# New instruction orders, an unsplit first half of z, and four output evictions on VectorE in a graph-LSTM kernel

### Which function is being tuned?

```python
h = relu(einsum('ts,bsh->bth', adj, x @ Wg0 + bg0))
h = relu(einsum('ts,bsh->bth', adj, h @ Wg1 + bg1))
for p in range(1, 5):
    nw = T // p
    wins = h[:, :nw * p, :].reshape(B * nw, p, H)
    last = lstm_last(Wih[p-1], Whh[p-1], bih[p-1], bhh[p-1], wins)   # p steps, gates i f g o
    h = h.at[:, arange(nw) * p + p - 1, :].set(last.reshape(B, nw, H))
x = layernorm(x + h)
g = einsum('bjf,kfo->kbjo', x, W)
y = diag(adj) * g[0] + triu(adj, 1) @ g[1] + tril(adj, -1) @ g[2] + bias
out = layernorm(x + y)
```

### What does the change do?

All five lists are reordered. The first half of chunk 0's z is copied in fp32, a quad of four batches at a time (`zf`), into `y`, and `gh/0.0` multiplies it with the unsplit Wg0, one matmul a bank in place of three. The loads of Wg0 are issued ahead of the second half of x. ScalarE's first instruction is a sigmoid of one column. In the last chunk (`DUAL`) VectorE makes the eviction of batches 3, 7, b and f (`eg`) in place of ScalarE. The starts and ends of the lists, and the code:

```diff
+DUAL = (CHUNKS - 1,)
 "SP":
-        ld/.adj xf/0.0 xg/0.0 xg/0.1 ld/.bg ld/.w ld/.l1 ld/.2 xg/1.0 xg/1.1 ld/.3 ld/.4 ld/.post xt/0. xg/2.0
+        ld/.adj xf/0.0 xg/0.0 ld/.bg ld/.w xg/0.1 ld/.l1 ld/.2 xg/1.0 ld/.3 xg/1.1 ld/.4 ld/.post xt/0. xg/2.0
...
 "PE":
-        gz/0.0:01 b0/.:2 b1/.:3 gh/0.0:01 gz/0.1:23 gy/0.0:01 gh/0.1:23 gk/0.0:01 gy/0.1:23 gz/1.0:45 gk/0.1:23
-        x/0.100:670 gh/1.0:45 gz/1.1:23 x/0.102:167 x/0.101:045 x/0.103:230 gy/1.0:45 gh/1.1:67 wp/.:1 gk/1.0:45
+        gz/0.0:01 b0/.:2 gh/0.0:01 b1/.:3 gz/0.1:45 gy/0.0:01 gh/0.1:45 gk/0.0:01 gz/1.0:23 gy/0.1:45 x/0.100:670
+        x/0.101:123 gk/0.1:01 gh/1.0:23 gz/1.1:45 x/0.103:670 x/0.102:123 gy/1.0:01 gh/1.1:23 wp/.:6 gk/1.0:01
...
 "ACT":
-        ez/0.0 wh/.2 ez/0.1 wh/.3 ek/0.0 wh/.4 ez/1.0 ek/0.1 act/0.100g act/0.100i act/0.100o ez/1.1 th/0.100
+        zf/0.0 zf/0.1 ez/0.1 wh/.2 wh/.3 ek/0.0 ez/1.0 wh/.4 act/0.100g act/0.100i act/0.100o act/0.101g act/0.101i
...
-        sq/7.4 sq/7.5 ev/7.6 ev/7.7 ev/7.4 ev/7.5 sq/7.3 sq/7.2 sq/7.0 sq/7.1 ev/7.3 ev/7.2 ev/7.0 ev/7.1 sq/7.c
-        sq/7.d sq/7.e sq/7.f ev/7.d ev/7.c ev/7.f ev/7.e sq/7.b sq/7.a sq/7.8 sq/7.9 ev/7.a ev/7.b ev/7.8 ev/7.9
+        sq/6.8 sq/6.9 sq/6.a ev/6.9 ev/6.8 ev/6.a ev/6.b sq/7.6 sq/7.4 sq/7.7 sq/7.5 ev/7.6 sq/7.3 ev/7.4 ev/7.5
+        sq/7.0 sq/7.1 sq/7.2 ev/7.0 ev/7.1 ev/7.2 sq/7.c sq/7.d sq/7.f sq/7.e ev/7.d ev/7.c ev/7.e sq/7.9 sq/7.b
+        sq/7.a sq/7.8 ev/7.a ev/7.8 ev/7.9
 "DVE":
...
+        eg/7.7 vv/6.84 uh/7.c4 ss/6.84 o/6.c4 ul/7.c4 rr/7.44 o/6.84 vv/7.44 ss/7.44 eg/7.3 rr/7.04 o/7.44 vv/7.04
+        ss/7.04 eg/7.f rr/7.c2 rr/7.e2 vv/7.c2 o/7.04 ss/7.c2 eg/7.b vv/7.e2 rr/7.a2 ss/7.e2 vv/7.a2 o/7.c2 ss/7.a2
+        rr/7.82 o/7.e2 vv/7.82 ss/7.82 o/7.a2 o/7.82
...
+def by_dve(chunk, b):
+    return chunk in DUAL and b % QUAD == QUAD - 1
...
         @block.scalar
+            act.wait_ge(masks_made, 3)
+            nc.scalar.activation(ssq1[:, 0:1], root_eps[:, 0:1], ACT.Sigmoid)
...
+                elif kind == "zf":
+                    q = int(what)
+                    if q == 0:
+                        act.wait_ge(first_quad, 1)
+                    elif at := fresh("gcn_sums", ("gz", 0, "0")):
+                        act.wait_ge(S["gcn_sums"], at)
+                    nc.scalar.activation(y[:, q * QUAD:(q + 1) * QUAD, :],
+                                         gcn_bank(("gz", 0, "0"))[:, q * QUAD:(q + 1) * QUAD, :],
+                                         ACT.Copy).then_inc(S["zf_ready"], 1)
...
+                elif kind == "eg":
+                    b = int(what, 16)
+                    q, slot = b // QUAD, quad_slot(c, b // QUAD)
...
+                    nc.vector.tensor_scalar(gs[:, slot, b % QUAD, 0:3, :].rearrange("t k d -> t (k d)"), sums[:, 0:3 * D],
+                                            rstd1[:, b:b + 1], None, ALU.mult)
+                    nc.vector.tensor_scalar(gs[0:T - 1, slot, b % QUAD, 3, :], sums[0:T - 1, 3 * D:4 * D],
+                                            rstd1[0:T - 1, b:b + 1], None, ALU.mult).then_inc(S["g_dve_ready"], 1)
...
                     if kind == "gh":
                         for k, bank in enumerate(BANKS[token]):
                             some = slice(k * QUAD, (k + 1) * QUAD)
+                            if (c, half) == (0, 0):
+                                if at := fresh("zf_ready", ("zf", 0, str(k))):
+                                    pe.wait_ge(S["zf_ready"], at)
+                                last = nc.tensor.matmul(ps[:, bank, :], wg0_sb[:, :], y[:, some, :], start=True, stop=True)
+                                continue
                             nc.tensor.matmul(ps[:, bank, :], wg0_hi[:, :], z_hi[:, some, :], start=True, stop=False)
...
+                            if kind == "gz" and (c, half, j) == (0, 0, QUAD - 1):
+                                last.then_inc(first_quad, 1)
```

More of the change, by code:

```diff
@@ new lines @@
+        gy/1.1:23 gh/2.0:45 gk/1.1:23 gz/2.1:45 x/0.301:701 x/0.300:623 x/1.102:704 gy/2.0:67 x/0.311:5123
+        x/0.310:0467 r/0.310 r/0.311 x/1.103:046 gk/2.0:01 x/0.320:5723 r/0.320 x/0.321:4601 r/0.321 x/1.200:572
+        x/1.201:346 gh/2.1:01 x/0.400:573 gz/3.0:01 x/1.211:2465 r/1.211 x/0.410:7301 r/0.410 x/1.210:2465 r/1.210
+        x/0.420:7301 r/0.420 x/1.300:246 x/1.301:573 x/2.100:012 x/0.430:4576 x/1.310:3012 r/1.310 r/0.430
+        x/1.311:3012 r/1.311 x/1.320:4576 r/1.320 x/2.101:301 gy/2.1:67 gh/3.0:01 w/0.4:2 w/0.5:3 w/0.6:4 w/0.2:5
@@ new lines @@
+        gy/4.0:01 x/3.103:453 gk/4.0:01 x/3.102:267 x/2.400:453 gh/4.1:01 x/3.201:264 gz/5.0:01 gy/4.1:23
+        x/2.410:7564 r/2.410 gk/4.1:23 x/3.200:017 x/3.211:5640 x/2.420:1237 r/2.420 x/4.100:123 r/3.211
+        x/2.430:7564 r/2.430 x/3.210:1023 x/4.102:756 r/3.210 x/4.101:410 x/4.103:234 a/0.c4:7 w/1.6:5 w/1.5:6
+        w/1.7:1 w/1.4:0 a/0.84:2 x/3.300:347 x/3.301:152 w/1.2:0 w/1.3:6 w/1.1:3 w/1.0:4 a/1.44:7 w/1.e:1 w/1.d:5
+        w/1.f:6 x/4.200:037 w/1.c:4 a/1.04:0 w/1.9:3 x/3.310:7610 r/3.310 w/1.8:2 w/1.b:5 w/1.a:4 x/4.210:7610
@@ new lines @@
+        r/4.210 x/3.311:3245 x/3.320:7610 r/3.311 r/3.320 x/4.300:324 x/4.201:756 x/3.321:1302 r/3.321 gh/5.0:45
+        x/4.310:7613 r/4.310 gz/5.1:45 x/4.211:0276 x/3.400:134 r/4.211 x/4.320:5134 r/4.320 x/3.410:0276 r/3.410
+        x/4.301:513 gy/5.0:67 gh/5.1:01 a/1.c4:4 x/3.420:2536 x/4.311:7014 r/4.311 r/3.420 w/2.7:7 w/2.6:2 w/2.4:3
+        x/4.321:0145 r/4.321 x/3.430:6270 r/3.430 x/4.400:145 gk/5.0:01 gz/6.0:45 gy/5.1:67 w/2.5:2 x/5.100:016
+        x/4.410:7014 r/4.410 x/5.101:523 gk/5.1:01 a/1.84:6 w/2.0:7 w/2.1:4 x/4.420:5230 r/4.420 x/5.102:164
@@ new lines @@
+        x/5.103:752 w/2.3:3 x/4.430:0164 r/4.430 x/5.200:752 x/5.201:016 w/2.2:7 a/2.44:2 w/2.d:6 w/2.f:4 w/2.c:5
+        x/5.210:0137 r/5.210 x/5.211:2560 r/5.211 x/5.300:137 w/2.e:2 a/2.04:5 w/2.b:6 w/2.9:3 x/5.301:017 w/2.8:2
+        x/5.310:4501 r/5.310 w/2.a:7 a/2.c4:2 x/5.311:3450 r/5.311 w/3.5:1 w/3.7:4 w/3.4:5 w/3.6:0 gh/6.0:23
+        gz/6.1:67 a/2.84:1 w/3.3:0 w/3.1:5 w/3.0:4 w/3.2:6 a/3.44:7 x/5.320:1235 r/5.320 w/3.d:4 w/3.f:2 w/3.c:3
+        gy/6.0:01 w/3.e:5 x/5.321:7630 r/5.321 a/3.04:1 w/3.9:2 w/3.8:3 w/3.b:4 w/3.a:5 gk/6.0:01 gh/6.1:67
@@ new lines @@
+        gz/7.0:23 x/5.400:540 x/6.101:167 x/6.100:523 x/5.410:4016 r/5.410 gy/6.1:23 gh/7.0:01 a/3.c4:7 w/4.4:6
+        w/4.7:5 x/5.420:4230 r/5.420 w/4.6:1 gk/6.1:23 w/4.5:7 a/3.84:4 gz/7.1:01 x/5.430:5462 r/5.430 x/6.102:370
+        gy/7.0:23 w/4.1:1 w/4.0:0 w/4.3:5 x/6.103:467 gh/7.1:23 gk/7.0:01 x/6.200:467 gy/7.1:23 x/7.101:401
+        x/7.100:672 x/6.210:3401 gk/7.1:67 r/6.210 x/6.201:236 x/7.103:740 x/7.102:123 x/6.300:674 x/6.211:1026
+        r/6.211 x/7.201:374 x/6.310:1026 r/6.310 x/7.200:374 x/6.301:102 x/7.211:6374 r/7.211 x/6.320:1026 r/6.320
@@ new lines @@
+        x/6.311:3741 r/6.311 w/4.2:0 x/7.210:2637 r/7.210 a/4.04:2 x/6.321:4105 r/6.321 w/4.8:4 w/4.9:1 x/7.301:637
+        x/7.300:205 w/4.a:6 w/4.b:3 a/4.44:4 x/7.311:1720 x/6.400:546 r/7.311 x/7.310:3546 r/7.310 x/6.410:1720
+        x/7.321:3546 r/7.321 r/6.410 x/7.320:3546 r/7.320 w/4.c:7 w/4.e:5 w/4.d:4 w/4.f:6 x/6.420:1203 r/6.420
+        x/7.400:476 a/4.c4:2 w/5.6:3 w/5.5:5 w/5.4:4 w/5.7:2 x/6.430:1076 r/6.430 x/7.410:5432 r/7.410 a/4.84:1
+        w/5.3:0 w/5.2:7 w/5.1:6 w/5.0:5 a/5.44:4 w/5.f:3 w/5.e:2 w/5.d:1 w/5.c:0 a/5.04:7 w/5.b:6 w/5.8:2
@@ new lines @@
+        act/1.103g act/0.311o act/1.103i th/0.311 act/1.103o th/1.103 ek/2.0 act/0.320g act/0.320i act/0.320f
+        act/0.320o th/0.320 act/0.321g act/0.321i act/0.321f act/0.321o act/1.200g th/0.321 act/1.200i act/1.201g
+        act/1.200o act/1.201i th/1.200 act/1.201o th/1.201 act/0.400g act/0.400i act/0.400o th/0.400 ez/3.0
+        act/1.211g act/1.211i act/1.211f act/1.211o th/1.211 act/0.410g act/0.410i act/0.410f act/0.410o th/0.410
+        act/1.210g act/1.210i act/1.210f act/1.210o th/1.210 act/0.420g act/0.420i act/0.420f act/0.420o act/1.300g
@@ new lines @@
+        act/1.300i th/0.420 act/1.301g th/1.300 act/1.301i act/1.300o act/1.301o act/2.100g act/2.100i th/1.301
+        act/2.100o act/1.310g act/1.310i act/1.310f act/1.310o act/0.430g th/1.310 act/0.430i act/0.430f act/0.430o
+        act/1.311g th/0.430 act/1.311i act/1.311f act/1.311o act/1.320g act/1.320i act/1.320f act/1.320o act/2.101g
+        act/2.101i act/2.101o sq/0.4 sq/0.5 sq/0.6 sq/0.2 th/2.100 ev/0.5 ev/0.4 ek/2.1 th/1.320 th/2.101 ez/3.1
+        sq/0.7 sq/0.3 ev/0.6 ev/0.7 ev/0.3 ev/0.2 act/2.102g act/2.102i th/1.311 act/2.103g th/2.102 act/2.102o
@@ new lines @@
+        act/2.103i ek/3.0 act/2.103o th/2.103 act/1.321g act/1.321i act/1.321f act/1.321o sq/0.1 act/2.200g
+        act/2.200i th/1.321 act/2.200o act/2.201g th/2.200 act/2.201i sq/0.0 act/2.201o act/1.400g th/2.201 ev/0.1
+        ev/0.0 act/1.400i act/1.400o th/1.400 act/2.210g act/2.210i act/2.210f act/2.210o act/2.211g act/2.211i
```

(133 more changed lines are left out.)

273 lines of the change are left out of this document (60 added, 213 removed), and 4 rows, old and new, of the table n.

### What does the profiler show before the change?

How to read it: one execution, slowest core, us unless ns; L and a number is a source line. 1 busy time by engine, 2 the same in 40 slices (tenths; PEclk the granted TensorE clock), 3 DMA queues, 4 the chain that set the end, 5 groups by cost and what they waited for, 6 DMA issues and landing times.

```text
span 719.3 us, 10625 instructions
## 1 busy us (share of the span) xinstructions
PE 706.8 (98%) x3774; PEld 459.0 (64%) x3774; DVE 604.6 (84%) x1206; ACT 538.4 (75%) x1200; POOL 101.8 (14%) x110
## 2 busy tenths in 40 slices
PE   7999999999999999999999999999999999999996
PEld 5886755575767656785577555766785555655563
DVE  4799888798989887798889897799698988779896
ACT  2676786769777787759749876867787978687995
POOL 1000000000111010013101010231202310022465
PEclk9999999999999999999999999999999999999998
DMA  6501000020112000021010000120010001000302
GB/s 192 178 31 31 1 1 1 0 89 1 31 59 88 1 31 1 0 55 58 36 30 0 30 1 1 43 81 25 30 59 1 30 30 60 1 31 3 115 29 88
DMA packets 8836, 28.27 MB, mean 39 GB/s; under 512 B 1232, under 2 KB 2640, under 8 KB 7760
## 3 DMA queue, kind: packets, MB, share of 16 engines
q1 hardware_dynamic: 8784, 27.61, 11.2%
HBM read 19.22 MB, written 8.39 MB: 38 GB/s over the span
## 4 chain that ended last, share of the span: by engine, by line
PE 93%; ACT 4%; POOL 1%; DMA 1%; DVE 1%; issue 1%; POOLq 0%; SPq 0%; ACTq 0%
PE ps L1134 14%; PE ps L1135 14%; PE ps L1136 14%; PE ps L1108 11%; PE ps L1148 7%; PE ps L1149 7%; PE ps L1150 7%; PE ps L1161 3%; PE ps L1163 3%; PE ps L1173 3%; PE ps L1174 3%; PE ps L1162 2%; ACT room L735 2%; PE ps L1097 1%; PE ps L1099 1%; PE ps L1098 1%
## 5 line engine op out<-in xcount | busy, mean ns | idle before, releaser
L702 ACT ACTIVATE gate<-ps,gate_bias 128x512 f32<-128x512 f32 (+1 forms) x504 | 294.1, 645 | 66.6 <-PE ps L1150 56.6
L1134 PE MATMUL ps<-h_hi,wih_hi 128*128 128x512 f16 (+1 forms) x408 | 142.1, 348 | 0.0
L1135 PE MATMUL ps<-h_lo,wih_hi 128*128 128x512 f16 (+1 forms) x408 | 141.8, 348 | 0.0
L1136 PE MATMUL ps<-h_hi,wih_lo 128*128 128x512 f16 (+1 forms) x408 | 141.8, 348 | 0.0
L640 POOL TENSOR_TENSOR rstd<-ssq,minus_half 128x2 f32<-128x2 f32 x64 | 59.3, 942 | 485.1 <-ACT junk_act L719 484.8
L711 ACT ACTIVATE gate<-cell 128x512 f32<-128x512 f32 (+1 forms) x144 | 83.9, 589 | 42.6 <-DVE cell L893 27.6
L1148 PE MATMUL ps<-prev_hi,whh_hi 128*128 128x512 f16 (+1 forms) x288 | 99.8, 347 | 0.0
L1149 PE MATMUL ps<-prev_lo,whh_hi 128*128 128x512 f16 (+1 forms) x288 | 99.8, 347 | 0.0
L1150 PE MATMUL ps<-prev_hi,whh_lo 128*128 128x512 f16 (+1 forms) x288 | 99.8, 347 | 0.0
L735 ACT ACTIVATE room<-ps,rstd 128x384 f32<-128x384 f32 x128 | 77.0, 601 | 15.0 <-POOL rstd L640 14.8
L1134 PEld LDWEIGHTS ps<-h_hi,wih_hi 128*128 128x128 f16 x408 | 39.9, 98 | 39.9 <-issue 6.9
(11 more groups left out here) (94 smaller groups left out, 1268.7 us busy)
## 6 DMA issues: line engine op xcount, KB each, us to landing
xt<-x_lanes SPq DMA_DIRECT2D x8, 1024.0 KB, 4.8
xg<-x SPq DMA_DIRECT2D x15, 512.0 KB, 3.7
out<-v SPq DMA_DIRECT2D x14, 512.0 KB, 2.6
room<-w_ih SPq DMA_DIRECT2D x4, 256.0 KB, 4.4
room<-w_hh SPq DMA_DIRECT2D x3, 256.0 KB, 5.4
xg<-x SPq DMA_DIRECT2D x2, 256.0 KB, 3.5
out<-v SPq DMA_DIRECT2D x2, 256.0 KB, 2.2
out<-v SPq DMA_DIRECT2D x4, 128.0 KB, 1.7
```

Of the source, the lines that this page charges most:

```text
L702: nc.scalar.activation(gate[c % STREAMS][slot_of(unit)][:, g, 0:w], ps[:, BANKS["x", c, unit][j], 0:w], ACT.Tanh if g == GG else ACT.Sigmo ...
L1134: nc.tensor.matmul(o, w_hi[:, g, :], x_hi, start=True, stop=False)
L1135: nc.tensor.matmul(o, w_hi[:, g, :], x_lo, start=False, stop=False)
L1136: last = nc.tensor.matmul(o, w_lo[:, g, :], x_hi, start=False, stop=s == 0)
```

### What were the times without the change?

| | before |
|---|---|
| time, median of 3 runs | 723.76 us (722.54 to 723.99) |
| the profiled execution | 721.19 us |
| its span | 719.3 us |
| TensorE matmul (PE) busy | 706.8 us, 98% |
| VectorE (DVE) busy | 604.6 us, 84% |
| ScalarE (ACT) busy | 538.4 us, 75% |
| GpSimd (POOL) busy | 101.8 us, 14% |
| the chain that ended last | PE 93%, ACT 4% |

### Faster or slower?

Run time stayed within half a per cent, down by 0.39%.

| | before | after |
|---|---|---|
| median of 21 runs each, taken together | 722.99 us | 720.2 us |
| lowest and highest | 721.19 to 726.33 us | 718.54 to 722.61 us |
| the profiled execution, and its span | 721.19 us, 719.3 us | 718.54 us, 716.8 us |

The ratio is 0.9961, 95% interval 0.9948 to 0.9974: the change takes off 2.8 us (0.0039 x 722.99). Both profiled executions are the shortest of their runs, so the traces differ by a little less than the medians, by 2.5 us.

A forecast was written before the change was run, and what follows sets the result against it. TensorE was taken to bound the kernel from about 30 to 680 us, with ScalarE pacing the output at the end. 723.76 less 2.0 (start) less 2.2 (end) gave 719.6 us, range 716.5 to 723.5.

The forecast's parts named there:

- the start: Where TensorE waits for the first chunk's conversions: product starts near 8.2 us, not 10.62; 2.4 less 0.4, about 2.0 us gained.
- the middle: From about 30 to 680 us, TensorE has no idle stretch: a new order buys nothing unless it opens a stall.
- the end: Where ScalarE paces the output: VectorE takes four evictions, 2.9 us off that chain, part comes back; 2.2 us gained.
- The unsplit product's cost: First product after z: streams 1,024 fp32 columns in 1.95 us where the split form took about 1.5; gives back 0.4 us.
- the loss by a stall: Late roots leave TensorE waiting for gates, about 0.7 us in each of eight chunks; time near 725.5 us; chance 0.11 slower.
- The price of an eviction: At the output's end: VectorE pays about 0.85 us for each of four evictions, 3.4 us in all; ScalarE's cost 0.73.
- The sigmoid: ScalarE's first instruction: only moves a table load that TensorE never waited for; nothing gained.

### Why was the prediction right, and where its steps were not?

The kernel is 2.8 us faster (ratio 0.9961, 0.9948 to 0.9974), where 4.2 us were forecast: 720.2 us against a forecast of 719.6. The main cause of the measured outcome is the start: the start alone, with the middle and the end of before, made the kernel 4.1 us faster (719.55 against 723.82 us, ratio 0.9944, 0.9931 to 0.9956). The rest of the change gave part of that back.

- **The start was forecast at 2.0 us and measured at 4.1; the mechanism was right in the main, the size was short by half.** The forecast was that the first product after z, free of remainder and split weights, begins near 8.2 us in place of 10.62, as soon as its weights Wg0 have landed, and that it costs 0.4 us more unsplit. In the five traces with the new start and the new loads it began between 7.28 and 8.09 us, and what it waited for last was not Wg0 but ScalarE's copy of z (0.51 us of wait in the trace after); with the old start it began at 10.62 and 10.95. That 8.09 lies near 8.2 is luck. The unsplit product's cost was right (1.96 us for 1,024 columns; TensorE's work grew by 0.3 us). What the forecast left out is the order of the loads: with the old loads and all else of the new start the kernel gained 2.6 us (ratio 0.9964, 0.9950 to 0.9977) and not 4.1. The two were timed on different chips and their intervals just meet, but TensorE's loss up to 40 us differs by the same 1.5 us between their traces (3.4 against 1.9), and with the old loads the bias product in front of the first product waited 1.1 us for its bias. Not all of the 4.1 us is placed: between the traces of before and of the start alone TensorE's loss up to 40 us falls by 2.8 us and its work grows by 0.3, which makes 2.5. The trace of before is of its shortest execution, 721.19 us, so it may lack what a middling run loses; where, no run here shows.
- **The middle was forecast at nothing, and this step failed.** It was argued that no order can gain where TensorE has no idle stretch, which held, and the loss by a stall was left as a risk of 0.7 us in each of eight chunks. The new order did open stalls: TensorE loses 3.0 us between 40 and 676 us against 0.6 before. With the new middle and end and the old start the kernel was 1.4 us slower than before (ratio 1.0019, 1.0005 to 1.0033); with the new start and the old end, the new middle cost 1.0 us against the old one, and with the new start and the new end 1.3. The largest stall, 1.5 us between 150 and 200 us, follows a reciprocal root on GpSimd that took 2.3 us; TensorE's next product uses banks that wait for VectorE and ScalarE behind that root. Moving ScalarE's rounding ahead of the evictions took away the first of its two waits and lengthened the second, so which of the two engines holds that stretch is not settled.
- **The end was forecast at 2.2 us, and the runs give about 0.1; this step failed too.** Adding the new end to the new start, over the old middle, changed 719.55 into 719.41 us. The price of an eviction was right (forecast 0.85 us on VectorE, 0.80 in the chain). What failed is that VectorE's 1.34 us of idle time in one window of 6 us was taken as room for most of it: from 688 to 700 us VectorE was busy for 5.28 and 5.85 us of two such windows before and for 6.00 and 5.97 after, and the chain that ended last runs through it. By the traces of before and after, TensorE's loss from 676 us on falls from 5.4 to 3.7 us and 0.5 us are added behind its last matmul, 1.2 us gained. Part of that fall is the granted clock: before, it fell to half (1.2 GHz) at 712.87 us, under the last four matmuls, and the last pair of them took 1.06 us; with the start alone, at full clock, the same pair took 0.59:

```profile
713.62 1.06 PE L1174 MATMUL ps<-room,adj 128*128 128x256 f32 x2
...
712.45 0.59 PE L1221 MATMUL ps<-room,adj 128*128 128x256 f32 x2
```

  The clock fell ahead of the last matmuls in three of the four traces with the old end, and in none of the four with the new. Between two traces that kept full clock, with the new start and the old middle, the new end takes 0.5 us off TensorE's loss and adds 0.75 us behind its last matmul (4.99 to 5.74 us): nothing is gained, as the timed pair says.
- **The sigmoid was forecast at nothing.** It moves a table load that TensorE did not wait for before; it was not tried alone.

4.1 for the start, less 1.0 to 1.4 for the middle, and 0.1 for the end make 2.8 to 3.2 us; 2.8 were measured. That the forecast total came near is luck in part: one term was too small by 2.1 us, and two were too large by 1.0 to 1.4 and by 2.1.

### What carries over to other kernels?

Before a start is costed, list what each of its first products waits for, the small ones in front too: the small loads issued behind half a megabyte of input were worth about 1.5 us here. An engine that takes work off the pacing one must have its idle time where the chain needs it; a busy share of three quarters in one window is not room. And a new order over a stretch where the bounding engine never idles can only lose, so look there for waits that stand close to a reused buffer.
